# The second layer's bias of a mixture of experts: added by VectorE out of PSUM in place of a TensorE matmul, for tiles 0 to 36

## The edit

In tiles 0 to 36 the second layer has no bias matmul. VectorE reads the expert's number from the packed list into a register, and adds that expert's row of a table of biases (`bo_t`, a copy of all 8 biases on every partition, loaded once, 128 x 2048 values) as it takes the result out of PSUM. It does so in its step j for tile j-2, behind the low halves of that step and ahead of the routing work. ScalarE does not touch the results of these tiles; from tile 37 on (`COMBINE_AT` is 38) all is as before. To make room for the table, `vb` becomes two tensors and two of the five pairs of buffers for the results lie in tensors of the attention.

```diff
+BY_VECTOR = COMBINE_AT - 1
...
+        bo_t = mo("bo_t", [P, E * D], F32)
...
+            sp.wait_ge(q_ps, 2 * BLOCKS)
+            sp.wait_ge(zT_ps, 2 * BLOCKS)
+            sp.dma_start(bo_t[:], a["b_out"].broadcast_to([P, E * D])).then_inc(s_bo, 16)
...
             def take_y(j):
+                if j == BY_VECTOR:
+                    act.wait_ge(y_ready, j)
                 act.wait_ge(y_ps, j + 1)
...
-                if j >= 2:
+                if j - 2 >= BY_VECTOR:
                     take_y(j - 2)
...
+            packed = [None]
...
+            def expert_of(j):
+                n = int(j >= JB)
+                l = j - n * JB
+                if j in (0, PACK, JB):
+                    dve.wait_ge(ex_ready, (0, PACK, JB).index(j) + 1)
+                if l % PACK == 0:
+                    at = n * WORDS[0] + l // PACK
+                    packed[0] = nc.vector.value_load(ex_i[0:1, at:at + 1], min_val=0, max_val=E ** PACK - 1)
+                return (packed[0] >> (3 * (l % PACK))) & (E - 1)
+
+            def add_bias(j):
+                e = expert_of(j)
+                dve.wait_ge(y_ps, j + 1)
+                if j == 0:
+                    dve.wait_ge(s_bo, 16)
+                if j >= YRING:
+                    dve.wait_ge(s_ys[j % YRING], 16 * (j // YRING))
+                nc.vector.tensor_tensor(y_sb[:, j % YRING, :], pV[:, j % 2, 0:D], bo_t[:, bass.ds(e * D, D)],
+                                        ALU.add).then_inc(y_ready, 1)
...
                 if j + 2 < ALL:
                     x_low(j + 2)
+                if 2 <= j < BY_VECTOR + 2:
+                    add_bias(j - 2)
...
             def layer(out, hi, lo, w, e, ones):
-                pairs = [(ones[:], btab[:, bass.ds(e * D, D)])]
+                pairs = [(ones[:], btab[:, bass.ds(e * D, D)])] if ones is not None else []
...
                 layer(pV[:, j % 2, 0:D], hT_hi[:, j % 2, :], hT_lo[:, j % 2, :], 1, e,
-                      ones_b).then_inc(y_ps, 1)
+                      ones_b if j >= BY_VECTOR else None).then_inc(y_ps, 1)
```

More of the change, by code:

```diff
@@ L75 @@
 YU = 5
+YZ = 3
 YC_AT = JB + 9
 COMBINE_AT = JB + 7
+BY_VECTOR = COMBINE_AT - 1
 YRING = 16
@@ L186, in build @@
         kT_lo = kT
-        kb_hi, kb_lo = [], []
+        kb_hi, kb_lo, vb = [], [], []
         for b in range(BATCH):
@@ L191, in build @@
             kb_lo.append(sb(f"kb_lo{b}", [P, 2, HALF], F32R, early))
+            if b == 0:
+                vb.append(sb("vb0", [P, 2, CH, HH * VW], F32, early))
         sel = sb("sel", [P, 2, HALF], F32R, early)
@@ L195, in build @@
         m_sb = sb("m_sb", [P, 2, BN], F32R, early)
-        vb = sb("vb", [P, BATCH, 2, CH, HH * VW], F32, early)
+        vb.append(sb("vb1", [P, 2, CH, HH * VW], F32, early))
         prob = sb("prob", [P, 2 * CH * BN], F32, early)
@@ L248, in build @@
         lead = mo("lead", [P, E], F32)
-        le = mo("le", [1, LIST, SEGS], F32)
         word = mo("word", [1, WORDS[0]], F32)
         ex_f = mo("ex_f", [1, LIST], F32)
+        le = mo("le", [1, LIST, SEGS], F32)
         xg = mo("xg", [P, XRING, W], F32)
@@ L259, in build @@
         y_sb = mo("y_sb", [P, YRING, D], F32)
-        yc = [mo(f"yc{k}", [P, 2 * YU, D], F32) for k in range(TOPK)]
+        yc = [mo(f"yc{k}", [P, 2 * YZ, D], F32) for k in range(TOPK)]
         late.close()
@@ L291, in build @@
         s_out = sem("s_out")
+        s_bo = sem("s_bo")
         s_last, last_ready = [sem(f"s_last{t}") for t in range(GT[1])], sem("last_ready")
@@ L329, in y_of @@
                 return z2a[:, k * 2 * D:(k + 1) * 2 * D].rearrange("p (t d) -> p t d", t=2)
+            if u >= YZ:
+                return (zT_hi, zT_lo)[k][:, u - YZ, :].bitcast(F32).rearrange("p (t d) -> p t d", t=2)
             return yc[k][:, 2 * u:2 * u + 2, :]
@@ L494, in key_blocks @@
                         c("mask_k").unsqueeze(2).broadcast_to([P, HH, KV]), ALU.mult).then_inc(done, 1)
-            link(nc.gpsimd.memset(vb[:], 0.0))
+            nc.gpsimd.memset(vb[0][:], 0.0)
+            link(nc.gpsimd.memset(vb[1][:], 0.0))
             inv_std(0, 0, var1, rstd1)
@@ L507, in _ @@
             mask_v = c("mask_v").rearrange("p (k h) -> p k h", h=HH)
-            vb5 = vb[:].rearrange("p b a k (h w) -> p b a k h w", w=VW)
+            vb5 = [v[:].rearrange("p a k (h w) -> p a k h w", w=VW) for v in vb]
             for n in range(BATCH * CH):
@@ L514, in _ @@
                 nc.gpsimd.tensor_tensor(
-                    vb5[0:CLEN[k], b, :, k, h0:h1, 0:DH],
+                    vb5[b][0:CLEN[k], :, k, h0:h1, 0:DH],
                     c_sb[0:CLEN[k], n % BLK, 0:2 * nh * DH].rearrange("p (a h w) -> p a h w", a=2, w=DH),
@@ L522, in _ @@
                 for h in range(2):
-                    last = nc.gpsimd.tensor_copy(vb5[:, b, h, :, :, DH], mask_v)
+                    last = nc.gpsimd.tensor_copy(vb5[b][:, h, :, :, DH], mask_v)
             last.then_inc(v_ready, 1)
@@ L1413, in weigh @@
                         [(prob[0:CLEN[k], (h * CH + k) * BN + i * P:(h * CH + k) * BN + (i + 1) * P],
-                          vb[0:CLEN[k], b // 2, h, k, :]) for k in range(CH)]).then_inc(pv_ps, 1)
+                          vb[b // 2][0:CLEN[k], h, k, :]) for k in range(CH)]).then_inc(pv_ps, 1)
             def transpose_c(b):
```

## The computation

```python
x = x + tanh(g_xattn[0]) * attention(layernorm(x), ctx_1024, ...)     # 16 heads of 16, 77 keys
x2 = layernorm(x).reshape(2048, 256)
top_p, top_e = top_k(softmax(x2 @ router_w), 2)
# for each of the 4096 pairs (token, expert e):
h = gelu(x2[token] @ w_in[e] + b_in[e])
y = h @ w_out[e] + b_out[e]                 # the bias b_out[e] is what the change moves
x = x + tanh(g_ffn[0]) * (sum over the token's two pairs of y * top_p)
```

## The kernel as it stood

| | |
|---|---|
| time, median of 3 runs | 310.78 us (308.93 to 311.26) |
| profiled execution, its own time | 310.67 us |
| span of the profile | 308.9 us |
| busy PE / DVE / ACT / POOL | 261.1 / 160.1 / 128.1 / 151.4 us |
| first and last copy of a second layer's result | start at 170.9 and 295.9 us |

### Its profile

The page is one execution under the profiler, slowest core; times in us unless marked ns, Lnnn a source line. Parts: engine busy times, 40 slices in busy tenths (PEclk is TensorE's granted clock), DMA queues, the critical chain, the costliest instruction groups (busy, mean ns, idle before and its releaser), DMA issues.

```text
span 308.9 us, 5902 instructions
## 1 busy us (share of the span) xinstructions
PE 261.1 (85%) x1834; PEld 228.8 (74%) x1834; DVE 160.1 (52%) x501; ACT 128.1 (41%) x304; POOL 151.4 (49%) x184
## 2 busy tenths in 40 slices
PE   8698898989998998895888969859978879999930
PEld 4695577867987886683777959759967879999920
DVE  3787964357443449643147147223833433437664
ACT  4246234435226720310616135545524545665530
POOL 7659694684872200472701711752465654444530
PEclk9799997999999999998999979969997999999985
DMA  7900099448220000121150242332333254179555
GB/s 248 318 3 1 6 328 283 121 134 283 78 81 23 2 0 3 51 102 54 51 153 2 102 136 73 116 107 71 102 130 104 80 165 127 65 244 371 177 184 190
DMA packets 25839, 37.60 MB, mean 122 GB/s; under 512 B 3498, under 2 KB 22955, under 8 KB 25715
## 3 DMA queue, kind: packets, MB, share of 16 engines
q1 hardware_dynamic: 21074, 20.15, 21.7%
q0 software_dynamic: 3744, 10.24, 9.2%
q10 hardware_dynamic: 992, 6.84, 6.4%
HBM read 24.88 MB, written 18.39 MB: 140 GB/s over the span
## 4 chain that ended last, share of the span: by engine, by line
PE 43%; issue 18%; DVE 14%; POOL 13%; ACT 4%; DMA 3%; another core or an unknown queue 3%; ACTq 0%; POOLq 0%; DVEq 0%
PE pV L1287 14%; POOL y_rows L575 10%; PE pG L1287 8%; PE pS L1396 6%; PE pM L1287 4%; PE pM L1358 3%; POOL slots L567 2%; DVE mx L888 2%; PE pG L1328 1%; DMA yc<-y_rows 1%; DVE st L842 1%; ACT prob L649 1%; DMA x_sb<-in_x 1%; DVE xT_lo L1212 1%
## 5 line engine op out<-in xcount | busy, mean ns | idle before, releaser
L575 POOL DMA_INDIRECT y_rows<-y_sb,dst_i x46 | 45.8, 995 | 47.4 <-ACT y_sb L791 41.4
L1218 DVE TENSOR_TENSOR hT_lo<-pS,hT_hi 128x256 fp32r<-128x256 f32 x46 | 19.5, 424 | 63.0 <-ACT hT_hi L785 44.9
L1287 PE MATMUL pV<-vb,prob 123*128 123x136 f32 (+1 forms) x320 | 44.2, 288 | 3.1 <-issue 2.6
L1287 PEld LDWEIGHTS pV<-vb,prob 123*128 123x128 f32 (+1 forms) x320 | 40.9, 195 | 6.2 <-issue 5.8
L649 ACT ACTIVATE prob<-pS 123x512 f32<-123x512 f32 (+1 forms) x40 | 22.3, 595 | 34.0 <-PE pS L1396 33.7
L778 ACT ACTIVATE h_sb<-pM 128x256 f32<-128x256 f32 x46 | 17.8, 386 | 36.3 <-PE pM L1287 19.7
L888 DVE TENSOR_REDUCE mx<-pM 128x4 f32<-128x308 f32 x56 | 24.1, 472 | 13.7 <-PE pM L1358 12.9
L1287 PE MATMUL pM<-win_hi,xT_lo 128*128 x92 | 26.6, 289 | 2.0 <-issue 2.0
L567 POOL DMA_INDIRECT slots<-z2a,pos_u x16 | 15.9, 991 | 23.3 <-DVE pos_u L1122 18.6
L1660 PE MATMUL pS<-cst,h_sb 128*128 128x128 f32 x92 | 18.3, 282 | 10.4 <-DVE hT_lo L1218 10.4
L1287 PE MATMUL pM<-win_hi,xT_hi 128*128 x92 | 27.1, 294 | 0.0
(11 more groups left out here) (224 smaller groups left out, 664.1 us busy)
## 6 DMA issues: line engine op xcount, KB each, us to landing
xg<-slots SPq DMA_DIRECT2D x46, 128.5 KB
slots<-in_empty ACTq DMA_DIRECT2D x1, 3983.5 KB, 15.2
yc<-y_rows SPq DMA_DIRECT2D x10, 256.0 KB
x_sb<-in_x SPq DMA_DIRECT2D x4, 512.0 KB, 7.2
stage<-in_w_in SPq DMA_DIRECT2D x8, 256.0 KB, 3.0
stage<-in_w_out SPq DMA_DIRECT2D x8, 256.0 KB, 2.7
slots<-in_empty ACTq DMA_DIRECT2D x1, 1927.5 KB, 8.7
out<-x_sb SPq DMA_DIRECT2D x6, 256.0 KB
```

The source lines that it names most:

```text
L575: pool.indirect_dma_start(out=y_rows[int(j >= JB)], out_offset=bass.IndirectOffsetOnAxis(ap=dst_i[:, j:j + 1], axis=0), in_=y_sb[:, j % YR ...
L1218: nc.vector.tensor_tensor(hT_lo[:, j % 2, :], pS[:, 1, 0:D], hT_hi[:, j % 2, :].bitcast(F32), ALU.subtract).then_inc(h_lo, 1)
L1287: last = nc.tensor.matmul(out, l, r, start=(n == 0), stop=(n == len(pairs) - 1))
```

## Forecast, written ahead of the run

TensorE was taken to set the pace where busy throughout, with stalls between. Savings of 1.3 and 1.6 us less 1.0 us for VectorE's delays gave -1.9 us: 310.8 to 308.9 us, range 305.3 to 312.8 us.

## On the chip

New time over old: 1.0055, so slower.

| | before | after |
|---|---|---|
| time, median of 42 runs each | 309.94 us | 310.93 us |
| ratio | | 1.0055 (95% interval 1.0034 to 1.0076) |
| profiled execution, its own time | 310.67 us | 313.39 us |
| span of the profile | 308.9 us | 311.5 us |
| busy PE / DVE / ACT / POOL | 261.1 / 160.1 / 128.1 / 151.4 us | 261.7 / 173.6 / 115.4 / 151.2 us |

A forecast was written before the change was run, and what follows sets the result against it.

The forecast's parts named there:

- 2.9 us saved on TensorE: Expert stage: leaving out a second-layer matmul in 37 tiles saves 1.3 us in the last tiles and 1.6 us earlier.
- 1.3 in the last tiles: From 253 us on, some eleven tiles: TensorE sets the pace, so the whole saving of 0.12 us a tile counts.
- 1.6 in the earlier ones: In the 26 earlier tiles, half of 0.12 us each is saved; stalls not from TensorE swallow the rest.
- VectorE's part: From 203 to 226.5 us, VectorE's adds delay the routing and the next low halves: 1 us lost.
- the 4.4 us of 37 tiles: Expert stage: the most that leaving out the matmul could save, at 0.12 us a tile, at the full clock.
- all of it counts from 253 us on: Last stretch, some eleven tiles: TensorE is busy throughout, so the full saving of 1.3 us shows.
- the wait for the second layer that the forecast named: From 203 to 226.5 us: the add waits for the second layer before routing goes on; within the 1 us loss.
- The register work: VectorE gains register work besides its 37 adds; no size of its own was given.
- The price of one add: Each of VectorE's 37 adds is of the size of its 0.42 us subtraction.
- The way to the other side that was named: VectorE's longer stream meets another 5.96 us stall, giving about 314.9 us; chance of over 1% slower 0.13.

## Looking back

### Why the prediction was wrong

The forecast was 308.9 us, 1.9 us less than before, from three terms: 2.9 us saved on TensorE (1.3 in the last tiles, 1.6 in the earlier ones), and 1.0 us lost because VectorE's adds delay the routing work and the next low halves. Measured was 0.55% more, 310.93 us beside 309.94 (interval 0.34% to 0.76%).

**The main cause: VectorE's part was sized at 1.0 us and costs three to five.** With the adds made and TensorE's bias matmul kept, the kernel took 1.0156 of the time before, 4.8 us more (2.7 to 7.0). Beside it the change as a whole, at 1.0055, is 3.1 us faster, and that is what TensorE saves in company of the adds. Read the other way, the kernel with the matmul left out and no adds took 0.9957; the change is 3.0 us slower than that (1.0055 / 0.9957 = 1.0098; the two intervals together leave an estimated 1.3 to 4.8 us). The profiled expert stage agrees, at a mean granted clock of 0.93 in all three: from step 3 to step 39 of the interleaved tiles it took 102.79 us before, 100.63 with the matmul left out, 103.82 with the change. So 2.2 us were saved there and 3.2 us lost. A single profile is a weak witness, however: with the new layout and the table's load alone the stage took 104.64 us, at a granted clock of 0.90.

**That the saving is real is likely, and its size is not contradicted.** A second layer of six matmuls takes 0.72 us instead of 0.84. Of the 4.4 us of 37 tiles the forecast counted 2.9; the stage shows 2.2, the whole run without adds 1.3 (interval from 2.9 us saved to 0.2 lost), the change beside the adds with the matmul kept 3.1. The forecast that all of it counts from 253 us on was too high: without the matmul and without adds, the last eleven steps went from 23.37 to 22.68 us, 0.69 us, where 11 x 0.12 is 1.3.

**That VectorE's adds delay the routing was right; that this is worth 1 us in all was the step that failed.** The estimate took VectorE's busy time over a long stretch, 13.12 of 23.10 us, and saw room. But that busy time comes in bunches. In step 7, at whose end TensorE waits for the packed list of experts, VectorE was busy for 2.42 of 2.59 us before the change, and in step 15, in which it waits for the third stage's masks and for low halves, for 2.60 of 2.81 us. An add of 0.42 us does not fit, and each of these steps grew by 0.72 us, to 3.31 and 3.53; that is the 1 us of the forecast, and already more. The adds are the cause there: without adds the two steps took 2.26 to 2.81 and 2.78 to 2.96 us in five kernels, with adds 3.03 to 3.31 and 3.29 to 3.53 us in five others, whether or not the matmul was kept, the register used, or the add moved behind the routing work. Nor is it the wait for the second layer that the forecast named: in step 7 the add starts 0.06 us after the start of the instruction in front of it, and its second layer had ended 1.2 us earlier. VectorE did wait for the second layer ahead of two adds in steps 20 to 27, 4.3 us in all, but that stretch took 26.44 us beside 26.49 before. The adds alone, with the matmul kept and no register, cost 2.4 us (1.0078, 1.0042 to 1.0113).

**The register work was mentioned and given no price.** It is no cost by itself: with ScalarE copying, and VectorE finding the expert's row for nothing, the kernel took 1.0016 (0.9977 to 1.0055). In front of the adds it does seem to cost: 1.0156 with it and 1.0078 without, with the matmul kept; 1.0055 and 1.0011 without the matmul. That is 0.8% and 0.4%; the intervals of each pair overlap, so this part is likely, not shown. That single adds start later with the register is shown: in the change no add started sooner than 0.30 us after the end of its second layer, at a fixed address three did so after 0.04 to 0.10 us; and the adds of tiles 0, 16 and 31, ahead of which a packed word is loaded, started 0.45, 0.16 and 0.51 us after the start of the instruction in front, at a fixed address 0.06 us each. VectorE's busy time does not tell of it: with the matmul kept, it was 30.68 us in steps 3 to 19 with the register and 30.01 without, the stretch 55.14 and 53.73 us long. The Trainium skill, Perfetto Trace Analysis, section Sequencer Loop, says that a sequencer starts control instructions itself, while it only queues those for its engine. By that rule register work can delay an engine without showing as its busy time; these windows agree with it, and cannot prove it, as the granted clock differs too (0.88 and 0.90).

**The price of one add was no surprise.** The adds took 417 ns in the median, as the 0.42 us subtraction suggested. The Trainium skill, VectorE: DVE Perf Modes, in the section on the TRN2 errata, gives 120 cycles and one per element at 0.96 GHz from PSUM to SBUF; for 256 elements that is an estimate of 392 ns. The trace is 6% above it.

**The way to the other side that was named did not happen.** It was a second stall like VectorE's 5.96 us of idle time without a releaser. In the change that idle time was 4.86 us, and the layout with the table's load alone took 1.0022 (0.9981 to 1.0062).

**What stays open.** That the adds cost only because they stand ahead of routing results was tried and fell: behind the routing work of the same step the kernel took 1.0122 of before. There the chain runs from add to low halves to routing to the next add, 2.40 us a step, all on VectorE. With adds in tiles 17 to 36 alone the kernel took 1.0044 (0.9999 to 1.0090), which is too wide to say how much of the loss lies behind the routing. Of the 3.2 us by which the change's stage is longer than that without matmul and adds, 1.1 are seen at steps 7 and 15. Another 0.6 us lie in step 5, which ran at a granted clock of 0.58 in the change and 0.72 without matmul and adds; it was just as long with the layout and the table's load alone (3.39 us) and with adds in tiles 17 to 36 only (3.34 us), so this part may be chance. And 0.56 us lie in a single late step, which is 0.56 us shorter in three other kernels with adds. The rest is spread. Whole runs, which average over such chance, still show the loss; where more than half of it is made stays open, and the share of the granted clock in it could not be separated.

### What to carry to other kernels

Before moving work to an engine with idle time, look at when it is idle: here VectorE was busy for little over half of the routing stretch, and still had only 0.2 us free in each of two steps whose results TensorE waits for. Moving the operation behind those results does not help where the engine's work fills the step. Price the new operation by such a step, add the register work in front of it, and only then set it against what the other engine saves.

### What the runs showed of the hardware

The granted clock of TensorE was not the same for all kernels, though most of the program was. Its median over a kernel's runs was 0.940 for the change (44 runs) and 0.935 with the bias matmul left out (12), beside 0.945 to 0.952 for the kernel before (17, 29 and 23 runs, on three chips). With the same matmuls left out and the adds at a fixed address it was 0.9485 (12 runs) beside 0.946, so leaving out matmuls does not always come with a lower clock. The two levels differ by much: seven first-layer matmuls took 0.84 us at the full 2.4 GHz. In a stretch of after that ran at 1.2 GHz they took 1.49 us:

```profile
186.65 1.49 PE pM L1327 x7
```

Ahead of it TensorE had stood still in the middle of a layer, by 0.93 us, while it waited for nothing that the profile shows. What lowered the clock was not found; it may be why the kernel with the matmul left out gained 1.3 us over whole runs and 2.2 us in a stage at an equal clock.
